# Two attention layers with routed experts: row scatters paced by waits, a unit's loads and the weight copies moved

### Which function is being tuned?

```python
x = x + attn_a(layernorm(x))     # 16 heads of 16; causal; scores decay with distance
x = x + ffn(layernorm(x))
x = x + attn_b(layernorm(x))     # 16 heads of 16; causal
x = x + ffn(layernorm(x))

def ffn(x):                      # 2 shared experts and 32 routed ones, hidden width 176
    shared = sum(relu(x @ sw1 + sb1) @ sw2 + sb2 for each shared expert) / 2
    p, i = top_k(softmax(x @ router_w + router_b), 6); p = p / sum(p)
    routed = sum over the 6 chosen experts e of p_e * (relu(x @ rw1[e] + rb1[e]) @ rw2[e] + rb2[e])
    return shared + routed
```

### Which lines change?

It does four things. SP's store of the last batch is cut in two blocks, and unit 1's row and stack loads go between them, in phase 0; POOL's zeroing of that stack goes with them, behind the last projections. The five early copies move to attention steps 0 to 4 of layer 0, the expert weights in four slices of 8 experts, and the wait for them to the last step. The scatters get three semaphores per half in place of one, and POOL waits among them: for batches 0 and 1 after every third scatter, until all three have landed; for batches 2 and 3 before each scatter, until the third before it has landed. All waits for dispatched rows count three semaphores. The tiles have 256 rows before and after.

```diff
+AHEAD = 3
+PER = TPB * TOPK // AHEAD
@@ semaphores
-        s_disp = [sem(f"rows_dispatched{r}") for r in range(2)]
+        s_disp = [[sem(f"rows_dispatched{r}{c}") for c in range(AHEAD)] for r in range(2)]
@@ SP, before phase 0
-                    sp.dma_start(w2d, a["w2r"]).then_inc(s_init, 16)
-                    sp.dma_start(wsd, a["wsh"]).then_inc(s_init, 16)
-                    sp.dma_start(rows[0:TT], a["pads"]).then_inc(s_init, 16)
-                    for i in range(2):
-                        sp.dma_start(acc[i][NTOK:NTOK + TT]...
@@ SP, end of phase 0 (store_block(b, r) is the body of store_batch's loop over r)
                 load_stack(0, 0)
-                store_batch(B - 1)
+                store_block(B - 1, 0)
+                load_rows(1)
+                load_stack(1, 1)
+                store_block(B - 1, 1)
                 phase_end(sp, L, 0)
...
                 load_neg_max(0)
                 load_values(0, 0)
+                load_rows(2)
+                load_stack(2, 2)
                 for r in (1, 2):
-                    load_rows(r)
-                    load_stack(r, r)
                     load_values(r, r)
@@ SP, attention step u
                     if u == 0:
-                        sp.wait_ge(s_init, 80)
                         sp.wait_ge(s_bod, (L + 1) * NT)
                         sp.dma_start(xd.rearrange("(t p) d -> p t d", p=P), xv).then_inc(s_xst, 16)
+                    if L == 0 and u < 4:
+                        sp.dma_start(w2d[8 * u:8 * u + 8], a["w2r"][8 * u:8 * u + 8]).then_inc(s_init, 16)
+                    if L == 0 and u == 4:
+                        sp.dma_start(wsd, a["wsh"]).then_inc(s_init, 16)
+                        sp.dma_start(rows[0:TT], a["pads"]).then_inc(s_init, 16)
+                        for i in range(2):
+                            sp.dma_start(acc[i][NTOK:NTOK + TT]...
+                    if L == 0 and u == NU - 1:
+                        sp.wait_ge(s_init, 128)
                     for e in range(2 * u, 2 * u + 2):
@@ SP in phase 2, VectorE in normalise_rows and place_rows: the same form
-                    sp.wait_ge(s_disp[r], (L + 1) * (NBLK // 2 * TPB * TOPK * 16))
-                    apart(sp)
+                    for c in range(AHEAD):
+                        sp.wait_ge(s_disp[r][c], (L + 1) * (NBLK // 2 * PER * 16))
+                        apart(sp)
@@ POOL, end of phase 0 and start of phase 1
+                pool.wait_ge(s_pj, (L + 1) * (NBLK * 6))
+                pool.wait_ge(s_pl, (L + 1) * (NBLK * 4) + 4)
+                apart(pool)
+                for o in range(2):
+                    p.memset(stack32[64:P, 1, o], 0.0).then_inc(s_zero[1], 1)
                 phase_end(pool, L, 0)
 
-                for r in (1, 2):
-                    if r == 2:
-                        ...
+                for s in range(2):
+                    pool.wait_ge(s_pd[s], (L * B + B) * 64 + 64)
+                apart(pool)
+                for o in range(2):
+                    p.memset(stack32[64:P, 2, o], 0.0).then_inc(s_zero[2], 1)
@@ POOL, dispatch
                 def dispatch(b):
                     pool.wait_ge(s_pos, L * B + b + 1)
+                    if b:
+                        for c in range(AHEAD):
+                            pool.wait_ge(s_disp[1][c], (L * B + b) * (PER * 16))
                     apart(pool)
                     for t in range(2 * TPB):
                         for k in range(TOPK):
+                            n = t * TOPK + k
+                            if n >= AHEAD and b >= B - 2:
+                                r, m = divmod(n - AHEAD, TPB * TOPK)
+                                pool.wait_ge(s_disp[r][m % AHEAD], ((L * B + b) * PER + m // AHEAD + 1) * 16)
+                                apart(pool)
+                            elif n >= AHEAD and n % AHEAD == 0:
+                                r, m = divmod(n - AHEAD, TPB * TOPK)
+                                for c in range(AHEAD):
+                                    pool.wait_ge(s_disp[r][c], ((L * B + b) * PER + m // AHEAD + 1) * 16)
+                                    apart(pool)
                             pool.indirect_dma_start(
                                 rows, bass.IndirectOffsetOnAxis(ap=posu[b][:, t * 8 + k:t * 8 + k + 1], axis=0),
-                                rowb[b][:, t // TPB, t % TPB, :], None).then_inc(s_disp[t // TPB], 16)
+                                rowb[b][:, t // TPB, t % TPB, :], None).then_inc(s_disp[t // TPB][n % AHEAD], 16)
```

More of the change, by code:

```diff
@@ L402, in store_batch, with store_block @@
[L402 to L405, removed]
-                        apart(sp)
[L407 to L414, removed]
-                            sp.dma_start(
-                                vds[b * HG + u, :, r * TPB:(r + 1) * TPB, :],
-                                vst[:, r, :, HG * u:HG * u + HG, :].rearrange("p t h c -> p t (h c)")
-                            ).then_inc(s_vd[r], 16)
+                def store_block(b, r):
+                    n = L * NBLK + b * 2 + r
+                    sp.wait_ge(s_pl, n * 4 + 4 + 4)
+                    apart(sp)
+                    for m in range(2):
+                        for s in range(2):
+                            sp.dma_start(
+                                qks[m, s, ds(b * HG, HG), :, r * BLK:(r + 1) * BLK]
+                                .rearrange("(f e) w t -> (e w) f t", f=2),
+                                qkst[:, r, m, s].bitcast(F32)).then_inc(s_pd[r], 16)
+                    sp.wait_ge(s_vs, n + 1 + 1)
+                    for u in range(HG):
+                        sp.dma_start(
+                            vds[b * HG + u, :, r * TPB:(r + 1) * TPB, :],
+                            vst[:, r, :, HG * u:HG * u + HG, :].rearrange("p t h c -> p t (h c)")
+                        ).then_inc(s_vd[r], 16)
@@ L444, in _ @@
                 with sp.Fori(0, B - 1) as b:
-                    store_batch(b)
+                    for r in range(2):
+                        store_block(b, r)
                 sp.wait_ge(s_rowc, 16)
@@ L856, in normalise_rows @@
                     if 0 < b < B - 1:
-                        dve.wait_ge(s_disp[r], (L * B + b) * (TPB * TOPK * 16))
-                        apart(dve)
+                        for c in range(AHEAD):
+                            dve.wait_ge(s_disp[r][c], (L * B + b) * (PER * 16))
+                            apart(dve)
                     for j in range(TPB):
@@ L1383, in _ @@
                     qk_lo(B - 1, r)
-                phase_end(pool, L, 0)
-                for r in (1, 2):
-                    if r == 2:
[L1388 to L1392, removed]
+                pool.wait_ge(s_pj, (L + 1) * (NBLK * 6))
[3 more added lines that the diff above has]
+                    p.memset(stack32[64:P, 1, o], 0.0).then_inc(s_zero[1], 1)
+                phase_end(pool, L, 0)
+                for s in range(2):
+                    pool.wait_ge(s_pd[s], (L * B + B) * 64 + 64)
+                apart(pool)
+                for o in range(2):
+                    p.memset(stack32[64:P, 2, o], 0.0).then_inc(s_zero[2], 1)
                 pool.wait_ge(s_bo, L * 16 + 16)
```

5 lines of the change are left out of this document (3 added, 2 removed).

### What does the profiler show before the change?

One profiled execution on the slowest core, in us unless ns is written; L12 is line 12 of the kernel. 1 busy time (PEld: TensorE's weight loads), 2 busy tenths in 40 slices (PEclk: granted clock), 3 DMA queues, 4 the chain that ended last, 5 costly groups with the idle time before them and its releaser, 6 DMA issues.

```text
span 3491.3 us, 71965 instructions
## 1 busy us (share of the span) xinstructions
PE 2659.0 (76%) x17832; PEld 1972.4 (56%) x17832; DVE 2082.1 (60%) x4604; ACT 1640.8 (47%) x2861; POOL 1402.4 (40%) x1058
## 2 busy tenths in 40 slices
PE   7599984967935699999384999849579346899982
PEld 6355553534524588888372555535345235888882
DVE  8466662745523378888493666636455234777772
ACT  3145441423501288888340454314235003888882
POOL 3410013031054188888545000230400451888885
PEclk9799996978967799999797999879789668999996
DMA  9865442453444489888858744524534435898888
GB/s 329 188 131 101 79 117 81 91 148 91 128 163 151 155 154 156 153 154 155 175 193 165 133 90 90 122 73 89 149 83 142 173 139 163 153 156 151 153 155 196
DMA packets 317212, 494.50 MB, mean 142 GB/s; under 512 B 55659, under 2 KB 225005, under 8 KB 311725
## 3 DMA queue, kind: packets, MB, share of 16 engines
q1 hardware_dynamic: 224844, 361.85, 40.0%
q0 software_dynamic: 92160, 130.08, 22.0%
HBM read 264.26 MB, written 256.77 MB: 149 GB/s over the span
## 4 chain that ended last, share of the span: by engine, by line
PE 45%; issue 16%; DMA 11%; another core or an unknown queue 10%; DVE 8%; POOL 4%; DVEq 2%; SPq 1%; ACT 1%; POOLq 1%; ACTq 0%
PE ps L1524 10%; PE ps L1538 10%; PE ps L1555 9%; DMA expert_sum<-x,route_u 7%; PE ps L1805 3%; DMA split<-rows_scratch 3%; PE ps L1542 2%; PE ps L1528 2%; POOL expert_sum L1439 2%; PE ps L1823 2%; DVE split L1128 2%; PE ps L1726 1%; PE ps L1600 1%; PE ps L1715 1%
## 5 line engine op out<-in xcount | busy, mean ns | idle before, releaser
L1239 ACT ACTIVATE work<-ps 128x1024 f32<-128x1024 f32 (+3 forms) x768 | 594.2, 809 | 926.7 <-PE ps L1542 468.8
L791 DVE TENSOR_REDUCE small<-ps 128x1 f32<-128x512 f32 (+3 forms) x1216 | 730.2, 657 | 462.8 <-PE ps L1528 185.0
L1439 POOL DMA_INDIRECT expert_sum<-x,route_u x512 | 829.8, 1621 | 210.3 <-issue 98.8
L1524 PE MATMUL ps<-split 128*128 128x512 f32 (+3 forms) x1536 | 527.3, 418 | 311.1 <-DVE small L791 156.0
L1405 POOL DMA_INDIRECT expert_rows<-x x288 | 277.9, 965 | 1099.5 <-DVE x L945 991.8
L1524 PEld LDWEIGHTS ps<-split 128*128 128x128 f32 x1536 | 283.8, 205 | 516.3 <-DVE small L791 305.8
L1538 PE MATMUL ps<-split 128*128 128x512 f32 (+3 forms) x1536 | 508.6, 411 | 8.9 <-DMA split<-split 8.0
L1805 PE MATMUL ps<-split 128*88 128x256 f32 x3072 | 417.2, 285 | 92.8 <-DVE split L1128 61.8
L1805 PEld LDWEIGHTS ps<-split 128*88 128x88 f32 x3072 | 363.0, 155 | 140.5 <-issue 136.4
L1823 PE MATMUL ps<-split 97*128 97x256 f32 x3072 | 408.9, 282 | 2.2 <-DVE split L1143 2.0
L1823 PEld LDWEIGHTS ps<-split 97*128 97x128 f32 x3072 | 384.7, 189 | 2.8 <-issue 2.8
(11 more groups left out here) (178 smaller groups left out, 3223.3 us busy)
## 6 DMA issues: line engine op xcount, KB each, us to landing
x<-expert_rows SPq DMA_DIRECT2D x256, 320.0 KB
split<-qks_scratch SPq DMA_DIRECT2D x192, 256.0 KB
qks_scratch<-split SPq DMA_DIRECT2D x64, 512.0 KB, 5.0
expert_rows<-in_pads SPq DMA_DIRECT2D x65, 320.0 KB, 29.9
v_scratch<-work SPq DMA_DIRECT2D x64, 256.0 KB, 4.4
split<-v_scratch SPq DMA_DIRECT2D x32, 512.0 KB, 14.0
xT_scratch<-split SPq DMA_DIRECT2D x16, 1024.0 KB, 11.9
split<-xT_scratch SPq DMA_DIRECT2D x16, 1024.0 KB
```

Of the source, the lines that this page charges most:

```text
L791: v.tensor_reduce(cols[:, heads[0]:heads[0] + len(heads), i], ps[:, task_bank(n), 0:w * len(heads)].rearrange("p (h k) -> p h k", k=w), AX ...
L1239: c.activation(pexp[:, (s % 2) * 2 + h, :, BLK - w:], ps[:, 2 * h:2 * h + 2, BLK - w:], ACT.Exp).then_inc(s_pe, 1)
L1439: pool.indirect_dma_start(acc[r], bass.IndirectOffsetOnAxis(ap=idx[:, j, k:k + 1], axis=0), ye[:, r3, k, :], None, compute_op=ALU.add).the ...
L1524: last = mm(bank[:, e, :], stack[:, r, 0, h, i * P:i * P + P], stack[:, r, 1, h, first:first + w], start=e == 0, stop=not diagonal and e = ...
```

### What were the times without the change?

| what | value |
|---|---|
| median of 3 runs | 3484.1 us (3482.7 to 3485.5) |
| the profiled execution | 3493.5 us, span from first to last instruction 3491.3 us |
| busy TensorE, VectorE, ScalarE, POOL | 2659.0, 2082.1, 1640.8, 1402.4 us |
| mean granted TensorE clock | 0.881 of full speed |
| layer 0: attention step 0, phase 2, phase 3 | from about 152, from 966, from 1193 us |
| layer 1: attention step 0, phase 2, phase 3 | from about 1890, from 2702, from 2928 us |

### Did it help?

Run time went down by 10.0%.

The changed kernel takes 3138.5 us (median of 4 runs, 3133.9 to 3141.0) where the kernel before took 3484.8 us beside it (4 runs, 3482.7 to 3487.7). The ratio is 0.9004, with a 95% interval of 0.8989 to 0.902. The forecast was 3113 us, in a range of 3020 to 3280.

A forecast was written before the change was run, and what follows sets the result against it. The prediction took POOL's unbroken bursts of 48 scatters, which stall the other engines, as the bound. Terms 220 + 120 + 34 - 3 = 371 us, taken from the median 3484.1, gave 3113 us, in a range of 3020 to 3280.

The forecast's parts named there:

- Reading the bound: Whole kernel: scatter bursts on POOL stall the engines in attention and behind it; 26% of the chain has no engine's work.
- The fourth rival: Scatter bursts: engines stand still while a batch has scatters to issue, whatever their spacing; slower, 3609 us, chance 0.10.
- Batches 0 and 1: Attention: POOL waits after each third scatter until all three landed; 55 us gained per burst, 220 us in all.
- The cover of 124 us: Attention: VectorE needs the rows' second half 124 us after the burst's start; a batch of 100 to 123 us fits.
- Batches 2 and 3: Stage behind attention: each scatter waits for the third before it; 60 us gained per layer, 120 us in all.
- The first rival: All bursts: a wait between scatters is what matters, not density, so everything goes; 448 us gained, 3036 us, chance 0.25.
- The second rival: All bursts: density is the cause and the last two batches stay as they are; 251 us gained, 3233 us, chance 0.23.
- The turn: From projections to attention: unit 1's stack loaded ahead removes TensorE's wait; 17 us per layer, 34 us in all.
- The copies: Layer 0: weight copies moved to attention steps 0 to 4; 0 to 2 us gained, 0 to 10 lost, net -3.
- The slice was to hold SP's pad rows by 7 us more: Attention step 0, layer 0: a 1.8 MB slice of the expert-weight copy adds 7 us before the pads.
- that estimate: Weight slices in attention: on 8 engines, not 16, a slice lasts 14 us, not 7; term near -8, sum 3118 us.
- pacing would give nothing (3453 us): Bursts: scatters are not the cause, only the turn is won, 31 us; partly cured (3290 to 3480) has chance 0.10.

The follow-up runs named there:

- h_turn_back: Changed kernel with SP's loads of unit 1 again behind the negated maxima and GpSimd's zeroing behind the barrier; 3182.1 us.
- c_passed: Changed kernel, but each scatter from the fourth on has a wait that has long passed, not one for a landing; 3458.6 us.
- b_slide_all: Changed kernel with the sliding rule (a scatter waits for the third before it) for all four batches; 3325.8 us.
- i_copies_back: Changed kernel with the five early weight copies back before the projections of layer 0; 3134.6 us.
- e_narrow: Changed kernel without waits between scatters, each row sending 256 bytes in place of 1280, routed experts' result left out; 3431.0 us.
- l_even: Changed kernel without landing waits; 16 column memsets before each scatter in attention, 8 before each behind it; 3089.3 us, ratio 0.8856.
- g_best: Changed kernel without landing waits; memsets before each scatter: 16 in attention, 8 behind it, 1 in batch 3's second half; 3099.3 us, ratio 0.8861.

### Why was the prediction right, and where it was not?

**Reading the bound** was right in what it found, and too wide in what it claimed. The bursts held the 10% of the chain under "another core or an unknown queue", and without the waits between scatters that returns. The 16% of "issue", which the prediction counted with it to a quarter of the span, is 16% after the change too. The fourth rival (engines stand as long as a batch is issued) is out in its stated form: bursts of 114 to 125 us cost 0.6 us. But something like it is true of each unbroken run above some 5 us; a group of three stays below that.

**Batches 0 and 1**: 220 predicted, 222.6 measured in the burst steps, less 5.0 us that other steps lost. A quiet group took 5.8 us (2 x 1.27 + 3.29) where I had 6.25. But some groups took longer to land (the second one above waited 12 us for the first), so a batch took 114 to 125 us, not 100 to 123. The cover of 124 us, said to hold by 1 us, just failed to: VectorE's timeline has

```profile
617.17 1.06 DVE L872 TENSOR_SCALAR x<-x 128x256 f32<-128x256 f32 x3 [0.69 <-DMA expert_rows<-x]
```

and 4.4 us in *h_turn_back*, where the same burst took 128.5 us. That is the price that the prediction gave for a lost cover, the difference (128.5 - 124), though step 11 grew by 6.

**Batches 2 and 3**: 120 predicted, 108.0 measured, but by luck: two errors nearly cancel, and this is the step that failed. I let TensorE's pace set the stage at 160 us. In fact its work was done 126.8 us in, better than that, and then it waited for the scatters. The chain of waits runs through their landings (start, us, what):

```profile
838.13 7.10 DMA expert_rows<-x
...
846.04 7.63 DMA expert_rows<-x
...
854.47 5.53 DMA expert_rows<-x
```

I had taken landings of 3.41 to 4.86 us from the experts' scatters; behind attention, beside SP's loads, several took 5 to 8. Batch 2 needed 89 us, batch 3 could start only behind it and needed 73, and the first tile came 185 us in. (Before, it came 238.8 us in, 17 us behind the stage, so 160 us of stage would have made it 177.) "What is late next is the dispatch itself" was right. The weight load behind it went out at 1008.88 and had landed at 1021.4, one us before the first tile; the chain, however, runs through a wait that the prediction did not have, GpSimd's drain, the last thing that it does in the phase before the barrier (L360). TensorE's timeline, and that piece of the chain:

```profile
1022.54 2.27 PE L1821 MATMUL ps<-ident,x 128*128 128x128 f32 x8 [57.99 <-DMA osb<-in_b1r]
```

```profile
1005.65 9.54 POOLq L360
```

The slow landings may also be why these batches gained at all; no run separates this. The first rival's mechanism (a wait between scatters is what matters) fell with *c_passed*, and the forecast leaned on half of it. The second rival's (density) is the nearer one; its sum was wrong, since it assumed that the spacing behind attention would hardly change. Batch 2 went from 1.27 to 1.87 us per scatter (88.0 / 47), by waits for landings of 5 to 8 us. In attention, where the same rule gives 1.51 us, it leaves 49 of 56 us (*b_slide_all*). So the forecast's 120 came near for a reason that it did not have.

**The turn**: 34 predicted, 31.2 measured. SP's timeline has the last block's stores and the load of the maxima,

```profile
1695.02 2.90 SPq L404 DMA_DIRECT2D qks_scratch<-split  x4
1697.96 10.30 SPq L410 DMA_DIRECT2D v_scratch<-work  x4
...
1713.46 1.26 SPq L464 DMA_DIRECT2D split<-split  x2
```

and with the 183.2 us by which unit 0's maxima moved, the stores start at 1878 on the clock of before (1876 predicted), the load at 1897, 10 us late, the upper end of what was given. TensorE's 24 us are gone; its wait of 3.93 us for that load becomes 13.71, and unit 1's maxima follow without a gap.

**The copies**: -3 predicted, +1.5 in the account, and neither a loss nor a gain is shown. Among the kernels with the copies moved, unit 0's maxima come between 146.8 and 148.9 us; with the copies in front they come at 148.3 (before) and 149.5 (*i_copies_back*). Steps 1 to 4 of layer 0 take 37.3 us with them and without. The slice was to hold SP's pad rows by 7 us more; SP was held 16.5 us at the slice in place of 18.3 at the pads, so it took the pads' place in the same queue:

```profile
206.01 16.46 SPq L514 DMA_DIRECT2D w_scratch<-in_w2r  x1
```

The Trainium skill's page "DMA: Bandwidth & Descriptors", section "Why a DMA increments its semaphore by 16 and not by 1", ties the number of engines to the outermost dimension, which I took to be the 8 experts. The trace disagrees with that estimate. The second slice moved as 32 packets of 57,344 bytes between 252.6 and 258.6 us, some 16 of them at a time, and each in 2.1 to 2.7 us. The packets of the one copy of before (65,536 bytes in 2.4 us) ran as many at a time and as fast, so the slice was spread as widely as that copy, not half as widely. The mean busy share of the 16 DMA engines in the first part of it was 1.25, at 504 GB/s (over 1 because a packet counts whole where it starts):

```profile
252.00:256.00 4.00, 4.00 (x27) 2.91 (x26) 4.00 (x7) 2.81 (x4) 0.00 (x0) 1.00 1.25 504
```

Whether the slice, which is contiguous, was carried with another outermost dimension no run shows.

**The standing of the profile**: 25 us lie between 3113 and 3138.5. The sum was 11 us too high (371 against 3493.5 - 3133.9 = 359.6). The other 14 come from setting a gain made on a profiled execution 9.4 us above its median against that median, while the profiled execution of after lies 4.6 us below its own.

The Trainium skill's page "SBUF — State Buffer", section "Who interferes with whom", states that a DMA never contends with a compute engine. *e_narrow* agrees for the data: a fifth of the bytes, the same 98.5 us. What the prediction drew from it, that pacing would give nothing (3453 us), fell: scatters hold up the engines without their data doing so.

### What carries over to other kernels?

Indirect transfers issued one behind the other from GpSimd can cost the other engines nearly as long as the run lasts (here 56 of 61 us), though none of their queues shows it; look for waits without a name that coincide with such a run. Break the run rather than limit what is open: here even spacing of 1.74 us cured it in attention with no wait at all, and threes that land in full did so too, but took half as long again. Where the issue itself is on the path, as behind attention, a light pace was enough: 1.5 us throughout (*l_even*) did no worse than letting the tail run dense when TensorE has little left (*g_best*).

### What did the runs show of the hardware that was not expected?

- A scatter costs GpSimd 0.96 us for 128 rows and 0.90 for 64, and what it carries does not matter to the others: bytes (a fifth), rows (half) and passed waits left the steps at 98 to 104 us.
- What comes late is what ScalarE and VectorE need of TensorE: the matmul of 551.36 is answered at 573.01, and in the whole trace of before these two alone wait for "remote", TensorE never. Whether the matmul ends late or its signal comes late, and which part of the scatter's issue holds it, was not found; no kernel here separates GpSimd's time from the signals of the scatters' landing.
- The cost falls steeply with even spacing: excess 56 us at 1.27 us, 31 at 1.50, none at 1.74.
- A memset of one column took 0.044 us (0.35 us for eight), so eight of them stretched the distance by only some 0.2 us, part of them lying in the 0.30 us between two scatters.
- GpSimd's drain at the end of that phase lasted 9.5 us in the changed kernel, to 8 us behind the end of its last scatter's issue, and 10.5 us in *l_even*.
